# Gate and up tile pairs as seven block products, with input sums built in the down projection and routing worked out for all tokens at once

## The edit

A pair of gate tile and up tile is taken as a 2 x 2 block matrix: rows gate and up, columns the first and last 1,024 of the contraction. The input is 2 x 2 as well (contraction halves by token halves). Their product is formed from seven block products in place of eight, each 8 matmuls of 128x128 by 128x512. VectorE builds four sums of weight blocks for each pair (`s_ops`), and combines the products from PSUM by nine operations of 512 columns. The input sums T1 to T4 are made once a round during the down projection (`t_ops`). The weight ring has 6 slots in place of 11; SBUF is laid out anew. For the experts the rank products are added to single banks, and the token's weight is applied when y is accumulated. The side work of the down projection stands after half units, and the experts' inputs are reloaded in place. Logits are formed during the layer norm's transposes, and the routing of all 1,024 tokens in a few wide operations. The layer norm's transposed copy is scaled by ScalarE.

```diff
-FSLOT, FN = 2048, 11
+FSLOT, FN = 2048, 6
 # ring slots: gate and up pieces
+                if old[0] == "g":
+                    e.wait_ge(S["dS"], 4 * cnt)
 # TensorE, gate and up
-                for h in range(2):
-                    for k in range(KD):
-                        mm = e.matmul(pb[:, h * H2:(h + 1) * H2], w[:, k * 128:(k + 1) * 128],
-                                      XE[:, k * TW + h * H2:k * TW + (h + 1) * H2], ...)
+    def blk(self, e, bank, w, x, stride, start, stop):
+        for k in range(8):
+            mm = e.matmul(bank, w[:, k * 128:(k + 1) * 128], x[:, k * stride:k * stride + H2],
+                          start=(start and k == 0), stop=(stop and k == 7))
+        return mm
+            self.blk(e, a, wg, b11, TW, True, True).then_inc(S["pM1"], 1)
...
+            e.wait_ge(S["dS"], 4 * n + 2)
+            self.blk(e, b, self.sw(n, 1), self.bg(O_T2, 4096), H2, True, True).then_inc(S["pM6"], 1)
+            if m > 0:
+                self.m3(e, i, m - 1)
...
+            self.blk(e, c, wu, t3, t3s, True, True).then_inc(S["pM7"], 1)
+            e.wait_ge(S["aS1"], n + 1)
+            mm = self.blk(e, a, wg[:, 1024:], b21, TW, True, not ex)
+            if ex:
+                mm = e.matmul(a, self.bg(O_QB + m * 128, 128, 0, 64), self.bg(O_AW, H2, 0, 64), start=False, stop=True)
...
+            mm = self.blk(e, d, self.sw(n, 0), self.bg(O_T1, 4096), H2, True, not ex)
...
+            e.wait_ge(S["dV"], n + 1)
...
+            mm = self.blk(e, c, wu[:, 1024:], self.bg(O_T4, 4096), H2, True, not ex)
 # VectorE, weight sums of the next pair, and the pair's combinations
+            e.tensor_add(s1, a21, a22).then_inc(S["dS"], 1)
+            e.tensor_sub(s2, s1, a11).then_inc(S["dS"], 1)
+            e.tensor_sub(a21, a11, a21).then_inc(S["dS"], 1)
+            e.tensor_sub(s4, a12, s2).then_inc(S["dS"], 1)
...
+            e.tensor_add(U, b, SN).then_inc(S["dU2"], 1)
+            if m < KI - 1:
+                self.s_ops(e, i, m + 1, (0,))
+            if m > 0:
+                self.c12(e, n - 1, m - 1)
+            if m < KI - 1:
+                self.s_ops(e, i, m + 1, (1,))
+            e.wait_ge(S["pM7"], n + 1)
+            e.tensor_add(V, c, U).then_inc(S["dV"], 1)
...
+            e.tensor_add(a, a, SN).then_inc(S["dC11"], 1)
+            e.tensor_add(U, d, U).then_inc(S["dW"], 1)
+            e.tensor_add(c, c, V).then_inc(S["dC21"], 1)
+            e.tensor_add(V, d, V).then_inc(S["dC22"], 1)
+            e.tensor_mul(h0, c, h0).then_inc(S["dH0"], 1)
 # VectorE, down projection
-            e.tensor_add(yv, pv, yv).then_inc(S["dY"], 1)
+                    y = e.scalar_tensor_tensor(yv, P[2 + p % 2][:, half * H2:(half + 1) * H2],
+                                               ST[:, C_SC + t * 8 + i - 2:C_SC + t * 8 + i - 1], yv, ALU.mult, ALU.add)
...
+        e.tensor_sub(t1, b12, b11).then_inc(S["dT1"], 1)
+        e.tensor_sub(t2, b22, t1).then_inc(S["dT2"], 1)
+        e.tensor_sub(b12, b22, b12).then_inc(S["dT3"], 1)
+        e.tensor_sub(t4, b21, t2).then_inc(S["dT4"], 1)
```

More of the change, by code:

```diff
@@ L28 @@
 RSLOT, RN = 2560, 5
-FSLOT, FN = 2048, 11
[L30 to L45, removed]
+FSLOT, FN = 2048, 6
+O_AWD = 12288
+O_XE = 12800
+O_U, O_H = 29184, 49664
+O_XB = 29184
+O_DSC, O_SCQ, O_SOFT = 29184, 29184, 30592
+O_T1, O_T2, O_T4 = 31232, 35328, 39424
+O_GH = 43520
+O_QB = 54784
+O_AW = 56192
+O_AWN = 57216
+O_QBD = 57728
+O_DQA = 59776
+O_W128 = 60480
+O_SW = 61504
+O_SN = 66624
+O_OV = 67648
+O_MU, O_QAW = 67648, 69696
+O_BO, O_GWT = 70144, 70144
+O_G, O_T3A = 54784, 55808
+O_Z, O_WD, O_WC, O_SF, O_SS = 67648, 68672, 69184, 70208, 29184
+BIG_N = 71744
+C_SC = 240
 Y_RIN, Y_UA, Y_A, Y_I, Y_E2, Y_SC = 0, 2064, 4112, 6160, 8208, 10256
 RNAMES = " ".join("RG%d" % i for i in range(FN))
[L48 to L52, removed]
+XNAMES = " ".join("XT%d" % i for i in range(8))
+SEMS = ("LD HM IV XA0 XA1 XA2 XA3 WO0 WO1 XK BO GW SSW X1W W8 SF8 MU QA DQ QBL QDL SQ DS OUT " + RNAMES + " " + XNAMES + """
+pR pA pL pO pT pLG pM1 pM2 pM3 pM4 pM5 pM6 pM7 pD pMU pQA pDQ pG1 pGF pG2
+aN8 aR aC aRI aA aBE aL aXB aTE aS1 aG0 aG1 aEX aWC aEZ aSS aOUT aRS
+dMZ dN8 dHI dU dHM dB2 dSC dLR dBO dO dST dX1 dTE dT1 dT2 dT3 dT4 dLG dS dU2 dV dW dC11 dC12 dC21 dC22 dH0 dH1 dY dXE dAW dAWD
+dQB dQD dPB dWD dZ dSF dNR dN1 dVR dOUT V""").split()
+POS = ((2, 1), (3, 1), (4, 1), (5, 0), (5, 1), (6, 1), (7, 1), (8, 1), (9, 0), (9, 1), (10, 1), (11, 1), (12, 1),
+       (13, 0), (13, 1), (14, 1))
+XAT = {pos: x for x, pos in enumerate(POS)}
 def tiles_k_m(W, m, mc=128):
@@ L226, in sync_program @@
+        e.dma_start(out=z0[0:64, :].bitcast(I32), in_=self.d_inv[0:1, :].to_broadcast([64, 64])).then_inc(S["IV"], 16)
         e.wait_ge(S["aTE"], 8)
         e.wait_ge(S["dTE"], 8)
-        e.dma_start(out=self.d_x1, in_=self.XE[:]).then_inc(S["X1W"], 16)
+        e.dma_start(out=self.d_x1, in_=self.XE).then_inc(S["X1W"], 16)
+        e.wait_ge(S["aSS"], 1)
         dw = self.d_w.rearrange("(q r) t -> q r t", r=8)
[L230 to L235, removed]
@@ L236, in sync_program @@
-        e.wait_ge(S["SSW"], 256)
+        for r in range(8):
+            e.dma_start(out=dw[:, r, :], in_=self.bg(O_SS, TW, 0, 64)).then_inc(S["SSW"], 16)
+        e.wait_ge(S["SSW"], 128)
         e.wait_ge(S["X1W"], 16)
         dwf = self.d_w.rearrange("(f k r) t -> f k r t", k=8, r=8)
-        for i in range(1, NE):
+        x1q = self.d_x1.rearrange("p (h k t) -> p h k t", h=2, t=TW)
+        xeq = self.XE.rearrange("p (h k t) -> p h k t", h=2, t=TW)
+        for i in range(1, NE - 1):
             f = i - 1
[L241 to L251, removed]
-                for k in range(KD):
[L253 to L257, removed]
@@ new lines, in sync_program @@
+            if f > 0:
+                e.wait_ge(S["dQD"], 2 * f)
+            e.dma_start(out=self.bg(O_SOFT, H2, 0, 8), in_=dwf[f, :, 0, 0:H2]).then_inc(S["SF8"], 16)
+            e.dma_start(out=self.bg(O_SOFT, H2, 32, 40), in_=dwf[f, :, 0, H2:TW]).then_inc(S["SF8"], 16)
+            if f > 0:
+                e.wait_ge(S["pM3"], (i + 1) * KI)
+                for j in range(8):
+                    e.dma_start(out=xeq[:, :, j, :], in_=x1q[:, :, j, :]).then_inc(S["XT%d" % j], 16)
+                e.wait_ge(S["dAWD"], f)
@@ new lines, in gpsimd_program @@
+                o = O_U + (c % 2) * 10240 + j * 5120
+                e.dma_start(out=self.bg(o, 5120), in_=self.src("Wo%d_%d" % (c, j))).then_inc(S["WO%d" % (c % 2)], 16)
+            if c == 2:
+                e.wait_ge(S["dBO"], 32)
+                e.dma_start(out=self.bg(O_GWT, 1024), in_=self.src("gw")).then_inc(S["GW"], 16)
+        for n in range(FN, len(fp)):
+            i, r = divmod(n, FPER)
+            if r == 8 and i >= 2:
+                f = i - 2
+                e.wait_ge(S["pD"], i * 16)
+                e.wait_ge(S["dQB"], f + 1)
+                e.dma_start(out=self.bg(O_DQA, KI * 64), in_=self.src("dqa%d" % f)).then_inc(S["DQ"], 16)
+                e.dma_start(out=self.bg(O_QBD, D, 0, 64), in_=self.src("qbd%d" % f)).then_inc(S["QDL"], 16)
+                e.dma_start(out=self.bg(O_QBD, D, 64, 128), in_=self.src("qbd%d" % f)).then_inc(S["QDL"], 16)
+                e.dma_start(out=self.bg(O_DSC, D), in_=self.d_dsc[f:f + 1, :].to_broadcast([128, D])).then_inc(S["DS"], 16)
+            if r == 28 and 1 <= i < NE - 1:
@@ L464, in x1_transposes, with logits @@
         pt = self.P[3][:].bitcast(BF16)
-        xb = (t % 2) * 2048
         for k in range(KD):
-            mm = e.transpose(pt[:, k * 128:(k + 1) * 128], self.UH[:, xb + k * 128:xb + (k + 1) * 128], self.IDB[:])
+            mm = e.transpose(pt[:, k * 128:(k + 1) * 128], self.bg(O_XB + k * 128, 128), self.IDB[:])
         mm.then_inc(S["pT"], 1)
+    def logits(self, e, t):
+        S = self.S
+        e.wait_ge(S["aTE"], t + 1)
+        e.wait_ge(S["dTE"], t + 1)
+        if t == 0:
+            e.wait_ge(S["dO"], 29)
+            e.wait_ge(S["GW"], 16)
+        for k in range(KD):
+            mm = e.matmul(self.P[2][:, t * 64:(t + 1) * 64], self.XE[:, k * TW + t * 128:k * TW + (t + 1) * 128],
+                          self.bg(O_GWT + k * 64, 64), start=(k == 0), stop=(k == KD - 1))
+        mm.then_inc(S["pLG"], 1)
@@ new lines, in gate_up_pe @@
+            a, b, c, d = self.quad_banks(m)
+            ng, nu = FIDX["g%d_%d" % (i, m)], FIDX["u%d_%d" % (i, m)]
+            wg, wu = self.fslot(ng), self.fslot(nu)
+            if m == 0:
+                if i == 0:
+                    e.wait_ge(S["dO"], 28)
+                elif i == 1:
+                    e.wait_ge(S["dZ"], 1)
+                else:
+                    e.wait_ge(S["dXE"], (i - 1) * 16)
+            elif m == 1:
+                if i == 0:
+                    e.wait_ge(S["dLG"], 1)
+                    e.wait_ge(S["dO"], 30)
+                else:
+                    e.wait_ge(S["dY"], i * 16 - 1)
+            else:
+                e.wait_ge(S["aG0"], n - 1)
@@ L504, in gate_up_pe @@
```

(203 more changed lines are left out.)

549 lines of the change are left out of this document (268 added, 281 removed).

## The computation

```python
x = layernorm(x + attn(x))              # recurrent block: Wr, conv, Wa, Wi, scan, Wl, Wo
x = layernorm(x + ffn(x))
# ffn: 2048 wide, I = 1408; 2 shared halves and 8 experts, each over ALL tokens
scores = softmax(x @ gate_weight.T)                       # 64 columns
w_dense = top 6 of 64, at their places                    # T x 64
flat = w_dense[:, inv_mapping]; scalar = flat.sum(-1)     # T x 8 x 8, T x 8
soft = softmax(where(flat == 0, -1e9, flat))
for f in range(8):                                        # w = soft[:, f]
    xe = x + w @ muW.T
    gate = silu(xe @ gW.T + gs * rank8(xe, gqa, gqb, w))
    up = xe @ uW.T + us * rank8(xe, uqa, uqb, w)
    h = gate * up
    y += scalar[:, f] * (h @ dW.T + ds * rank8(h, dqa, dqb, w))
y += (silu(x @ sgW.T) * (x @ suW.T)) @ sdW.T              # I = 2816: two halves of 1408
```

## Baseline

| | |
|---|---|
| median of 3 runs | 3958.55 us (3957.53 to 3960.38) |
| profiled execution, its own time | 3959.12 us |
| its span | 3957.6 us (cores 3949.5 to 3957.6) |
| mean granted TensorE clock, by core | 0.986 to 0.988 |
| TensorE busy | 3783.6 us (96%) |
| VectorE busy | 1164.2 us (29%) |
| ScalarE busy | 604.7 us (15%) |
| chain that ended last | PE 92%, DMA 3%, DVE 2%, issue 2% |

### One profiled run, no edit

The page is one execution under the profiler, slowest core; times in us unless marked ns, Lnnn a source line. Parts: engine busy times, 40 slices in busy tenths (PEclk is TensorE's granted clock), DMA queues, the critical chain, the costliest instruction groups (busy, mean ns, idle before and its releaser), DMA issues.

```text
span 3957.6 us, 42962 instructions; the slowest of 8 cores (3949.5 to 3957.6 us)
## 1 busy us (share of the span) xinstructions
PE 3783.6 (96%) x17542; PEld 1666.7 (42%) x17896; DVE 1164.2 (29%) x1255; ACT 604.7 (15%) x591; POOL 316.6 (8%) x597
## 2 busy tenths in 40 slices
PE   7799999999999997999999999999999999999998
PEld 3344444444444443444444444444444344444443
DVE  3434355333333213113122131231321312313215
ACT  2244443444310200000000000000000000000001
POOL 1000000000000000001001000110010001100000
PEclk9999999999999998999999999999999999999999
DMA  7554444444673542546365444663644446636442
GB/s 119 86 95 76 78 71 83 74 80 74 160 128 54 113 73 38 100 80 113 57 130 93 74 107 69 110 115 59 128 88 74 107 70 115 115 59 126 79 81 92
DMA packets 112800, 360.33 MB, mean 91 GB/s; under 512 B 17248, under 2 KB 18528, under 8 KB 109408
## 3 DMA queue, kind: packets, MB, share of 16 engines
q0 software_dynamic: 83600, 296.39, 44.4%
q1 hardware_dynamic: 29008, 61.17, 5.0%
HBM read 640.21 MB, written 13.65 MB: 165 GB/s over the span
## 4 chain that ended last, share of the span: by engine, by line
PE 92%; DMA 3%; DVE 2%; issue 2%; ACT 0%; SPq 0%; POOL 0%; DVEq 0%; ACTq 0%; POOLq 0%
PE P L501 38%; PE P L539 18%; PE P L420 17%; PE P L377 10%; PE P L448 3%; PE P L626 2%; PE P L513 1%; PE P L611 1%; PE P L556 1%; DMA RING<-wstream 1%; DMA UH<-x1t 1%; DMA XE<-xt 1%; DMA BOB<-bo 1%; PE P L547 1%; DVE XE L976 0%
## 5 line engine op out<-in xcount | busy, mean ns | idle before, releaser
L501 PE MATMUL P<-XE,RING 128*128 128x512 bf16 x3766 | 835.9, 380 | 5.2 <-issue 2.0
L420 PE MATMUL P<-UH,RING 128*128 128x512 bf16 x3136 | 689.1, 380 | 29.6 <-DMA RING<-wstream 26.2
L501 PE MATMUL P<-XE,UH 128*128 128x512 bf16 x3133 | 693.9, 379 | 4.6 <-issue 1.6
L501 PEld LDWEIGHTS P<-XE,RING 128*128 128x128 bf16 x3840 | 373.0, 98 | 463.6 <-issue 24.1
L420 PEld LDWEIGHTS P<-UH,RING 128*128 128x128 bf16 x3200 | 313.4, 98 | 405.0 <-issue 28.5
L501 PEld LDWEIGHTS P<-XE,UH 128*128 128x128 bf16 x3200 | 310.1, 98 | 384.4 <-issue 16.1
L539 PE MATMUL P<-RING,UH 128*128 128x512 bf16 x1891 | 453.3, 386 | 9.6 <-ACT UH L735 6.8
L735 ACT ACTIVATE UH<-P 128x1024 bf16<-128x1024 f32 x110 | 112.7, 1024 | 2270.3 <-PE P L513 2017.1
L377 PE MATMUL P<-XE,RING 128*128 128x512 bf16 x1882 | 417.5, 382 | 24.7 <-DMA RING<-wstream 17.8
L905 DVE TENSOR_TENSOR UH<-P,UH 128x1024 bf16<-128x1024 f32 x88 | 107.8, 1224 | 1100.3 <-ACT UH L735 1100.3
L539 PE MATMUL P<-UH 128*128 128x512 bf16 x1549 | 375.2, 387 | 10.4 <-ACT UH L735 6.8
(11 more groups left out here) (117 smaller groups left out, 1542.1 us busy)
## 6 DMA issues: line engine op xcount, KB each, us to landing
RING<-wstream POOLq DMA_DIRECT2D x224, 512.0 KB, 9.6
UH<-wstream POOLq DMA_DIRECT2D x144, 512.0 KB, 9.5
RING<-wstream POOLq DMA_DIRECT2D x80, 640.0 KB, 6.5
UH<-x1t SPq DMA_DIRECT2D x128, 256.0 KB, 4.0
UH<-wstream POOLq DMA_DIRECT2D x8, 1280.0 KB, 18.8
RING<-wstream POOLq DMA_DIRECT2D x22, 384.0 KB, 7.5
XE<-xt POOLq DMA_DIRECT2D x8, 1024.0 KB, 21.8
YS<-xtok SPq DMA_DIRECT2D x8, 1024.0 KB, 25.1
```

Source lines behind the costliest of these rows:

```text
L420: mm = e.matmul(pb[:, h * H2:(h + 1) * H2], RING[:, b + k * 128:b + k * 128 + 128], UH[:, k * TW + h * H2:k * TW + (h + 1) * H2], start=(k ...
L501: mm = e.matmul(pb[:, h * H2:(h + 1) * H2], w[:, k * 128:(k + 1) * 128], XE[:, k * TW + h * H2:k * TW + (h + 1) * H2], start=(k == 0), sto ...
```

## Expected

TensorE was taken to bound the ten gate and up stages. Terms of -191, +23, -20, -25, +15 and +5 us sum to -193; with some 15 us kept back, the forecast was 3780 us, range 3745 to 3840.

## On the chip

The kernel now needs 5.1% less time.

The kernel became faster: 0.9487 of the time before, 95% interval 0.9414 to 0.9561. That is 3756 us against 3959.47 us. In some executions of every kernel here the cores of one die, or of both, are granted a lower clock and take longer (the median over all executions of the kernel after, 3917.7 us, holds such ones); those in which they take over 1% longer are left out of ratios and times, and stages and spans are compared on cores without it. The ratio rests on two executions of the kernel after, of 3773.84 and 3740.44 us; in the second the mean granted clock was 0.995 to 0.996 on all eight cores. The profiled execution took 3773.84 us; its cores span 3734.1 to 3772.3 us, the first four cores 3734.1 to 3738.6 us. Core 2 spans 3734.1 us, against 3957.6 us before: 223.5 us less.

The account below looks back on a forecast made before the run.

Parts of the forecast that it names:

- 880 matmuls fewer, by their pace: Gate and up stages: 8 of 64 matmuls fewer in each of 110 pairs, at 0.217 us each, 191 us less.
- experts' rank products: Experts' pairs: four rank products, set on single banks, cost 0.217 us each instead of 0.151, 23 us more.
- routing: Routing in wide operations removes most of the 25.5 us that TensorE waits for it, say 20 us.
- input sums, other down projection waits: Side work spread over half units removes some 25 of the 30.8 us of waits on the input sums.
- recurrent block and layer norm: At the layer norm: a longer chain, charged at 5 us more.
- weight ring at a round's start: Ring of 6 slots: VectorE waits for the second up piece, 0 to 4 us in nine rounds, charged 15 us.
- first round's start: Start of the first round: the prediction gave it no term, 0 us.
- reserve for small waits: Between the many short blocks: some 15 us kept back for small waits.
- VectorE keeps pace: Gate and up pairs: VectorE's new load, near 9 us a pair, fits within TensorE's 13 us.
- The strongest way to a slower end: VectorE late for every pair: 2 us in one block of seven gives about 3985 us; chance of slower 0.04.

## Review

### Why the prediction was right in direction, and where its sum missed

The kernel went from 3959.47 us to 0.9487 of it, 3756 us; the forecast was 3780 us (3745 to 3840). The main cause of the gain is the one that was forecast: 880 matmuls fewer in the gate and up stages, which TensorE bounds. With one block product a pair put back alone, the span of a core grew by 185 us (3734 to about 3919 us) with VectorE's work unchanged. But several other terms missed, and that the time fell within the range is in part luck. On one core, whose span fell by 223.5 us where the sum had 178:

| term | forecast, us | measured, us |
|---|---|---|
| 880 matmuls fewer, by their pace | -191 | -190 |
| experts' rank products | +23 | +63 |
| routing | -20 | -45.5 |
| input sums, other down projection waits | -25 | -25.5 |
| recurrent block and layer norm | +5 | -29.2 |
| weight ring at a round's start | +15 | about 0 |
| first round's start | 0 | +3.7 |
| reserve for small waits | +15 | about 0 |

The measured column comes from the stage lengths, with the products that moved from one stage to the next put where they were. The matmul term is worked out: 880 x 0.2158 us, the pace of the stage that has nothing else in it (131.2 us over 608). The terms were off by some 135 us in all, taken without their signs; with them 45.5 us were left. The execution of the kernel after in which every core had a granted clock of 0.995 or more took 3740.4 us, 5 us below the range; the other one that the 3756 us rest on took 3773.8 us, with a mean granted clock down to 0.985.

**VectorE keeps pace: right.** The forecast gave it 9 us of work a pair against 13 us of TensorE. It was busy 89.97 us of an expert's gate and up stage of 147.8 us, 8.2 us a pair, and all of TensorE's idle time ahead of the 6160 matmuls of the block products came to 12.8 us, 2.8 of it waits for VectorE.

**Experts' rank products, from 0.151 us each in overlapping groups of four to 0.217 us each on single banks: mis-sized.** The count and the lost overlap were seen, the prices were not. By the stage lengths the four of a pair cost 0.80 us before (160.8 against 152.0 us without them, over 11 pairs), not 0.60, and 1.53 us after (147.8 against 131.2 us, and 0.2 us that moved to the down projection), not 0.87. Three of them have 64 rows, and alone between 128-row products each costs 0.21 us more than a 128-row one. With those three run on all 128 rows a core's span fell from 3734.1 to 3683.3 us. The forecast took its price from the busy time of overlapping products, which holds nothing of what stands before and behind a group of them; the timeline around one group does. The Trainium skill, "TensorEngine Tiling (Array Packing)", section "Key Properties", says that changing the tiling mode drains TensorE. The trace agrees: the loss is there with 64 rows and gone with 128, 0.21 us a product, and the weight load of a 64-row product does not start ahead of the product, as that of a 128-row one does.

**Routing in the first down projection, 20 us saved: mis-sized by half.** The forecast counted TensorE's 25.5 us of waits alone. In the kernel before, each of the seven waits of 2.8 to 4.1 us was followed by matmuls at the lower of the two clock levels for part of a unit: its 22 matmuls took 6.4 to 7.7 us where 4.9 is usual, and the granted clock was 0.88 over the stage. With nothing but one small product moved a unit later in the old kernel, the stage went from 123.7 to 88.9 us: 21.3 us of waits and 13.5 us of clock. The whole change brought it to 79.9 us, 78.2 without the block product that moved in. Some 4 us of that are work moved and not saved: the logits' 128 small matmuls left this stage. The page before shows a dip to 8 tenths in its line of granted clock where this stretch lies. The Trainium skill, "TensorE: Matmul & The Clock Gate", section "HAM oscillation — how this bites in real kernels", describes the same thing for waits on transfers: a stage that waits again and again starts each burst at the low clock. The trace agrees, here for waits on VectorE: behind one of 3.9 us the granted clock was 0.50 for at least 2 us, and 1.00 after 4 us.

**Recurrent block and layer norm, 5 us lost: wrong sign, 29.2 us were gained.** The change also issues the four 1 MB input loads of the block's second pass one by one, seven weight pieces apart, where they had stood together, and the forecast had no term for it. In the kernel before TensorE waited 26.2 us there, its longest single wait, for a weight piece issued behind those loads. The loads spread alone, in the old kernel, gave 24 us. The other 5.4 us lie in the rest of the block, where TensorE's wait for VectorE ahead of the output projection is 5 us shorter; no run took that apart.

**A shorter ring of weight slots that makes a round's start wait, 15 us: did not come about.** The second up piece was indeed asked for only when the down projection had ended, and VectorE did wait for it, 14.8 us in nine rounds. But in one expert's round it landed 5 us after its issue (median of all pieces 5.9 us), not the 9.6 us of the old kernel's median, and VectorE had done the sum 2 us before TensorE came to the last product. The old median stood for landings of 4.5 to 34.6 us; that a piece lands sooner with little in the queue ahead of it fits, but no run shows it apart.

**First round's start, no term: 3.7 us lost.** The first pair's third block product waits 2.1 us for VectorE's weight sums, as there is no earlier pair to build them behind, and two blocks of the logits (0.9 us) stand there now.

**Waits on the experts' inputs in the down projections, 25 of 30.8 us saved: right in size, not in its parts.** All 30.8 us went. So did 15 us of other waits that the forecast did not count, 13.5 of them for ScalarE's last activation at a round's end. A new one came, 12.5 us in eight rounds, for VectorE's update of y behind the rank product that two units end on. So 46.0 us of waits in the nine later down projections fell to 12.5 us, but the time from their start to the kernel's end shrank by 25.5 us only; where the other 8 us went was not traced.

**The strongest way to a slower end**, VectorE late at every block, did not happen: TensorE's waits for it at the block products came to 2.8 us in the whole kernel.

### What to carry to other kernels

Where TensorE bounds a stage and VectorE has room for the sums (here it ended up busy for 61% of the stage), trading matmuls for elementwise sums pays at nearly the full price of the matmuls: 185 us of 190. Here each sum stands so that its result is due some products later; no run tried a tighter order. Read every part of a diff against the chain of waits: a few lines that moved loads gave 24 us here, as much as lay between 3780 and 3756 us. And price a wait of TensorE with what the matmuls behind it take, and a narrow product with its neighbours in the timeline, not with its own row.

### What the runs showed of the hardware that was not expected

- A matmul on 64 of 128 rows, alone between full ones, delays TensorE by 0.21 us more than a full one, though it streams the same 512 columns (2.16 against 1.95 us from one to the next with eight matmuls between). Its weight load starts together with it, where that of a full one starts 0.21 us ahead.
- Seven waits of TensorE, of 2.8 to 4.1 us and one a unit of 22 matmuls, were each followed by 1.5 to 2.7 us lost at the lower clock (granted clock 0.50): some 13 us, against 25.5 us of waiting.
